# Convolution planes stored by row of blocks, border copies of the rows in use only, and an fp8 cast on GpSimd instead of VectorE

### What is the reference?

```python
V = _conv1x1(x, Wv, bv)
QK = _conv1x1(x, Wqk, bqk)
... # windows, softmax(q k + bias + mask) v, back to the image: out
Vp = jnp.pad(V, ((0, 0), (0, 0), (2, 2), (2, 2)), mode='reflect')
conv = lax.conv_general_dilated(Vp, Wdw, (1, 1), 'VALID', feature_group_count=C, dimension_numbers=('NCHW', 'OIHW', 'NCHW'))
conv = conv + bdw[None, :, None, None]
return _conv1x1(conv + out, Wp, bp)
...
x = x + _L0_conv_ref(_ln_c(x), ...)
t = _to_tokens(x)
t = t + _L0_ffn_ref(_ln_t(t), ...)   # relu(q_acc(q_mul(h) W1 + b1)), then W2: q_mul rounds to fp8
```

### What does the change do?

`v_own` was laid out channel by channel (a plane of 6 rows of 17 blocks, 102 elements, per channel). Now it is laid out row by row: each of the 6 rows holds 96 channels of 17 blocks, and a row is 1633 elements long. A border copy of a chunk before was one run of 2431 elements (9724 bytes) per partition; now it is one run of 408 elements (1632 bytes) per partition and row in use, so 4 rows in a plain band and 5 in the last. In the last band the copies from the row below are split in two, so that a chunk has 20 copies instead of 14. The views of the matmuls, of the evictions and of the mixed edges follow; a V tile that crosses a row end is stored by two ScalarE instructions instead of one. Apart from that, the cast to `z8` moves from VectorE to GpSimd, ahead of GpSimd's last residual; VectorE no longer waits for its own relu there.

```diff
--- before.py
+++ after.py
@@ -33,8 +33,9 @@
 MAIN_WRAP = -(-(WROWS + 1) * NB // UNIT)
 UNITS, UNITS_WRAP = MAIN_UNITS + EDGE_UNITS, MAIN_WRAP + EDGE_UNITS
 UNITS_CORE = PLAIN * UNITS + UNITS_WRAP
-SLOTS = NB * (WROWS + 2)
+ROW = C * NB + 1
 PAD = 32
+AREA = 9792
 
 KEY_RUNS = ((1, 2, 6, 2, 4), (0, 0, 2, 2, 8), (0, 0, 2, 0, 2), (1, 2, 6, 0, 2), (0, 6, 8, 0, 8), (1, 2, 6, 4, 8))
 FIRST_ROWS, OUTER, LAST_ROWS = 8, 20, 32
@@ -60,8 +61,8 @@
         conv_halo = sb("conv_halo", [128, C, 64])
 
         win = sb("win", [C + 1, (WROWS + 1) * NB, 128])
-        v_own = sb("v_own", [128, PAD + C * SLOTS + PAD])
-        area = sb("area", [128, C * SLOTS])
+        v_own = sb("v_own", [128, PAD + (WROWS + 2) * ROW + PAD])
+        area = sb("area", [128, AREA])
         kept = sb("kept", [128, 5600])
         wqk_s = sb("wqk_s", [C + 1, 2 * C])
         wv_s = sb("wv_s", [C + 1, C])
...
...
@@ -263,35 +264,37 @@
         def halo_copies(w):
 
             own, other, side = 64 * w, 64 * (1 - w), 1 if w else -1
-            yield own, own + LAST_ROWS, -NB
-            yield own + 16, own + FIRST_ROWS, NB
-            yield own + 32, other + OUTER, side
-
-        def copy_borders(eng, w):
+            yield own, own + LAST_ROWS, 16, -1, 0
+            yield own + 16, own + FIRST_ROWS, 16, 1, 0
+            yield own + 32, other + OUTER, 16, 0, side
+            yield own + 48, other + LAST_ROWS, 4, -1, side
+            yield own + 52, other + OUTER, 4, 1, side
+            yield own + 56, other + LAST_ROWS + 12, 4, -1, 0
+            yield own + 60, other + FIRST_ROWS + 8, 4, 1, 0
+
+        def border_copies(wrap):
+
+            return 20 if wrap else 14
+
+        def copy_borders(eng, w, wrap):
 
             for k in range(2):
                 eng.wait_ge(s_st[k], 16 * UN // 2)
             for c0 in range(0, C, CHUNK):
-                a, n = SLOTS * c0 + NB, SLOTS * CHUNK - NB
-                for to, of, shift in halo_copies(w):
-                    eng.dma_start(view(area, a, 16, (1, n), at=to), view(v_own, PAD + a + shift, 16, (1, n), at=of)
-                                  ).then_inc(s_halo[c0 // CHUNK], 16)
-                for to, of, shift in corner_copies(w):
-                    eng.dma_start(view(area, a, 4, (1, n), at=to), view(v_own, PAD + a + shift, 4, (1, n), at=of)
-                                  ).then_inc(s_halo[c0 // CHUNK], 16)
-
-        def corner_copies(w):
-
-            own, other, side = 64 * w, 64 * (1 - w), 1 if w else -1
-            yield own + 48, other + LAST_ROWS, side - NB
-            yield own + 52, other + OUTER, side + NB
-            yield own + 56, other + LAST_ROWS + 12, -NB
-            yield own + 60, other + FIRST_ROWS + 8, NB
+                for to, of, parts, down, side in halo_copies(w):
+
+                    def copy(row, source, rows):
+                        eng.dma_start(view(area, ROW * row + NB * c0, parts, (ROW, rows), (1, NB * CHUNK), at=to),
+                                      view(v_own, PAD + ROW * source + NB * c0 + side, parts, (ROW, rows), (1, NB * CHUNK),
+                                           at=of)).then_inc(s_halo[c0 // CHUNK], 16)
+                    copy(0, 1 + down, WROWS if wrap and down == 1 else rows_of(wrap))
+                    if wrap and down == 1:
+                        copy(WROWS, 0, 1)
 
         def conv_tile(n):
 
             r, g = divmod(n, 4)
-            return view(v_own, PAD + NB * (1 + r) + 1 + 4 * g, 128, (1, 4), (SLOTS, C))
+            return view(v_own, PAD + ROW * (1 + r) + 1 + 4 * g, 128, (1, 4), (NB, C))
 
         @block.sync
         def _(sp):
@@ -326,7 +329,7 @@
 
             def body(band, wrap, nxt):
                 sp.wait_ge(s_ve, units_of(wrap))
-                copy_borders(sp, 0)
+                copy_borders(sp, 0, wrap)
                 sp.wait_ge(s_arrived, 4)
                 sp.sem_clear(counted)
                 sp.sem_clear(s_arrived)
@@ -440,14 +443,16 @@
                 return last
 
             def body(band, wrap, nxt):
-                nb, units = NB * rows_of(wrap), units_of(wrap)
+                rows, units = rows_of(wrap), units_of(wrap)
+                nb = NB * rows
                 pe.wait_ge(s_ve, units)
                 qk(0)[1].then_inc(s_qk0, 1)
 
                 groups = channel_groups(nb)
 
                 def out_of(g, k, w):
-                    return ps[64 * w:64 * w + 64, CONV_BANKS[g % 6], nb * k:nb * k + nb]
+                    return ps[64 * w:64 * w + 64, CONV_BANKS[g % 6], nb * k:nb * k + nb].rearrange(
+                        "p (r b) -> p r b", b=NB)
 
                 def from_own(g):
                     c0, n = groups[g]
@@ -456,17 +461,17 @@
                     for k in range(n):
                         for w in range(2):
                             mm(out_of(g, k, w), conv_own[:, c0 + k, 64 * w:64 * w + 64],
-                               view(v_own, PAD + SLOTS * (c0 + k) + NB, 128, (1, nb)), start=(k == 0), stop=False)
+                               view(v_own, PAD + ROW + NB * (c0 + k), 128, (ROW, rows), (1, NB)), start=(k == 0), stop=False)
 
                 def from_halo(g):
                     c0, n = groups[g]
                     for chunk in range(C // CHUNK):
                         if c0 <= CHUNK * chunk <= c0 + n:
-                            pe.wait_ge(s_halo[chunk], 16 * 14)
+                            pe.wait_ge(s_halo[chunk], 16 * border_copies(wrap))
                     for k in range(n):
                         for w in range(2):
                             last = mm(out_of(g, k, w), conv_halo[64 * w:64 * w + 64, c0 + k, :],
-                                      view(area, SLOTS * (c0 + k) + NB, 64, (1, nb), at=64 * w), start=False,
+                                      view(area, NB * (c0 + k), 64, (ROW, rows), (1, NB), at=64 * w), start=False,
                                       stop=(k == n - 1))
                     last.then_inc(s_cv, 1)
 
@@ -639,17 +644,19 @@
                 act.wait_ge(s_v, u + 1)
                 edge, first, n = unit_of(u, wrap)
 
-                def part(a, parts, offset):
-                    return copy(view(v_own, PAD + first + offset, parts, (SLOTS, C), (1, n), at=a),
-                                ps[a:a + parts, bank, 0:C * n].rearrange("p (b c) -> p c b", b=n))
-                if edge and wrap:
-                    for a, offset in ((0, SLOTS), (32, 0), (64, SLOTS), (96, 0)):
-                        last = part(a, 32, offset)
-                elif edge:
-                    part(0, 128, 0)
-                    last = part(0, 128, NB * (WROWS + 1))
+                def put(t, row, b, n):
+                    return copy(view(v_own, PAD + ROW * row + b, 128, (NB, C), (1, n)),
+                                ps[:, bank, C * t:C * (t + n)].rearrange("p (b c) -> p c b", b=n))
+                if edge:
+                    last = put(0, 0, first, n)
+                    if not wrap:
+                        last = put(0, WROWS + 1, first, n)
                 else:
-                    last = part(0, 128, NB)
+                    row, b = divmod(first, NB)
+                    head = min(n, NB - b)
+                    last = put(0, 1 + row, b, head)
+                    if head < n:
+                        last = put(head, 2 + row, 0, n - head)
                 last.then_inc(s_ve, 1)
 
             for c in range(0, C, CHUNK):
@@ -673,7 +680,7 @@
 
             def body(band, wrap, nxt):
                 act.wait_ge(s_ve, units_of(wrap))
-                copy_borders(act, 1)
+                copy_borders(act, 1, wrap)
 
                 act.wait_ge(s_qk0, 1)
                 copy(q_s, ps[0:C, qk_bank(0), :], SCALE)
@@ -850,13 +857,14 @@
                 groups = channel_groups(nb)
                 for g, (c0, n) in enumerate(groups):
                     dve.wait_ge(s_cv, g + 1)
-                    v.tensor_copy(view(v_own, PAD + SLOTS * c0 + NB, 128, (SLOTS, n), (1, nb)),
-                                  ps[:, CONV_BANKS[g % 6], 0:n * nb].rearrange("p (c b) -> p c b", c=n)).then_inc(s_ce, 1)
+                    v.tensor_copy(view(v_own, PAD + ROW + NB * c0, 128, (NB, n), (ROW, rows), (1, NB)),
+                                  ps[:, CONV_BANKS[g % 6], 0:n * nb].rearrange("p (c r b) -> p c r b", c=n, r=rows)
+                                  ).then_inc(s_ce, 1)
                 dve.wait_ge(s_ce, len(groups))
 
                 def slot(row, b, *dims):
-                    return view(v_own, PAD + NB * (1 + row) + b, 128, (SLOTS, C), *dims)
-                mixes = [(slot(0, NB - 1, (NB, rows)), slot(0, 0, (NB, rows)), 12)]
+                    return view(v_own, PAD + ROW * (1 + row) + b, 128, (NB, C), *dims)
+                mixes = [(slot(0, NB - 1, (ROW, rows)), slot(0, 0, (ROW, rows)), 12)]
                 if wrap:
                     mixes.append((slot(WROWS - 1, 1, (1, NB - 1)), slot(WROWS, 1, (1, NB - 1)), 14))
                 for m, (own, more, col) in enumerate(mixes):
```

(15 more changed lines are left out.)

### What did one profiled run look like?

The page is one execution under the profiler, slowest core; times in us unless marked ns, Lnnn a source line. Parts: engine busy times, 40 slices in busy tenths (PEclk is TensorE's granted clock), DMA queues, the critical chain, the costliest instruction groups (busy, mean ns, idle before and its releaser), DMA issues. The chain is left out here.

```text
span 1088.2 us, 34753 instructions; the slowest of 8 cores (1062.6 to 1088.2 us)
## 1 busy us (share of the span) xinstructions
PE 833.8 (77%) x13965; PEld 643.0 (59%) x13965; DVE 752.8 (69%) x2481; ACT 604.6 (56%) x1223; POOL 494.4 (45%) x451
## 2 busy tenths in 40 slices
PE   0775888888776588888877578888877667898875
PEld 0654766666555476666655466666655456666653
DVE  0282278999982157999986157899998014469997
ACT  0184057878652037878754037978754102678874
POOL 4151035666661025666664025566665100356675
PEclk9998789999976779999988789999985678879997
DMA  9535511112124711112113811112122460001111
GB/s 285 159 95 88 114 53 46 55 51 68 46 66 78 121 50 45 53 46 67 52 60 72 140 57 46 53 46 68 53 64 76 72 114 16 17 17 46 45 46 58
DMA packets 39011, 76.33 MB, mean 70 GB/s; under 512 B 6784, under 2 KB 35656, under 8 KB 36288
## 3 DMA queue, kind: packets, MB, share of 16 engines
q1 hardware_dynamic: 35649, 54.67, 19.1%
q10 hardware_dynamic: 3200, 19.40, 7.7%
HBM read 41.55 MB, written 12.58 MB: 50 GB/s over the span
## 5 line engine op out<-in xcount | busy, mean ns | idle before, releaser
L611 ACT ACTIVATE kept<-ps 64x256 f32<-64x256 f32 (+3 forms) x384 | 187.8, 489 | 244.4 <-issue 131.0
L611 ACT ACTIVATE area<-ps 128x384 f32<-128x384 f32 (+4 forms) x449 | 222.4, 551 | 169.0 <-PE ps L601 69.0
L950 POOL TENSOR_TENSOR small<-small,power 128x4 f32<-128x4 f32 (+3 forms) x109 | 142.2, 1305 | 104.5 <-DVE small L768 102.2
L853 DVE COPY v_own<-ps 128x476 f32<-128x476 f32 (+2 forms) x58 | 37.9, 657 | 183.1 <-PE ps L468 183.1
L980 POOL TENSOR_TENSOR area<-area 128x768 f32<-128x768 f32 x64 | 94.2, 1473 | 135.4 <-DVE area L888 135.4
L774 DVE TENSOR_SCALAR area<-kept,meanvar,small 128x96 f32<-128x96 f32 x315 | 130.3, 468 | 0.1
L931 DVE TENSOR_SCALAR area<-area,cols 128x512 f16<-128x512 f16 x192 | 122.4, 691 | 0.2 <-ACT area L611 0.2
L371 PE MATMUL ps<-wv_s,win 97*64 97x96 f32 x1428 | 94.1, 281 | 26.0 <-ACT win L611 23.6
L468 PE MATMUL ps<-area,conv_halo 64*64 64x68 f32 (+1 forms) x1536 | 66.6, 245 | 57.7 <-DMA area<-v_own 57.7
L1001 POOL TENSOR_TENSOR area<-area 128x384 f32<-128x384 f32 x64 | 58.5, 913 | 109.9 <-DVE area L939 109.9
L881 DVE TENSOR_TENSOR area<-ps,table 128x384 f32<-128x384 f32 x144 | 66.2, 506 | 52.3 <-PE ps L438 50.0
(11 more groups left out here) (73 smaller groups left out, 1624.8 us busy)
## 6 DMA issues: line engine op xcount, KB each, us to landing
kept<-in_xr SPq DMA_DIRECT2D x93, 192.0 KB, 2.4
area<-in_xw SPq DMA_DIRECT2D x64, 192.0 KB, 2.4
out<-area SPq DMA_DIRECT2D x64, 192.0 KB, 1.9
area<-v_own SPq DMA_DIRECT2D x48, 151.9 KB
area<-v_own ACTq DMA_DIRECT2D x48, 151.9 KB
conv_own<-in_own ACTq DMA_DIRECT2D x4, 1536.0 KB, 16.8
conv_halo<-in_halo ACTq DMA_DIRECT2D x4, 768.0 KB, 29.1
area<-v_own SPq DMA_DIRECT2D x64, 38.0 KB
```

What stands on the lines that cost most here:

```text
L611: return nc.scalar.activation(o, i, ACT.Copy, scale=scale)
L950: gp.tensor_tensor(small[:, k, 2, lo:hi], small[:, k, 1, lo:hi], power[:, lo:hi], ALU.pow).then_inc(s_rl, 1)
```

### How fast was the old version?

| | |
|---|---|
| time, median of 3 (lowest to highest) | 1086.23 us (1085.3 to 1089.08) |
| the profiled execution: time, span of its slowest core | 1090.0 us, 1088.2 us |
| spans of the 8 cores | 1062.6 to 1088.2 us |
| busy: PE, DVE, ACT, POOL | 833.8 (77%), 752.8 (69%), 604.6 (56%), 494.4 (45%) us |
| border copies, all bands | 96 of 151.9 KB and 128 of 38.0 KB |

### Did it help?

The edit saved 8.3% of the run time.

The changed kernel took 998.59 us (median) against 1085.76 us: a ratio of 0.9172 (95% interval 0.9115 to 0.9229). One of its four runs (1021.1 us) was in the chip's slower state, with a granted clock of 0.83 to 0.85 on cores 4 to 7, and is left out of the ratio. The forecast was 1034 us, at the lowest 1008.

A forecast was written before the change was run, and what follows sets the result against it. VectorE (19.66 of 20 us busy) was taken to bound the steady steps, border copies the convolution stages. Terms: -31 + 6 - 31 + 4 = -52 us, thus 1034 us, range 1008 to 1068.

The forecast's parts named there:

- two mechanisms: Cast moved off VectorE shortens the steady steps; border copies carrying fewer rows cut TensorE's waits in the convolution stages, -31 us.
- The steady steps of the plain bands: Three plain bands: cast off VectorE takes 0.75 us off each of about 42 steady steps, -31 us.
- The last band: Last band's steps: VectorE has no 1.91 us of normalising, so GpSimd with the cast becomes the limit, +6 us.
- The convolution stages of the plain bands: Copies carry 4 rows of 6, ending 13 us earlier at the same rate; 9 us taken for each band.
- The last band's convolution stage: Last band's border copies carry 5 rows of 6; 4 us gained there, out of TensorE's 57.7 us of waits.
- Matmuls over rows and split stores of V: Matmuls over rows of 17 blocks and split stores of V cost +4 us.
- the extra costs: The +4 us given to matmuls over rows of 17 blocks and split stores of V.

### Why the direction was right and the size too small

The change made the kernel faster by 87 us (1085.76 to 998.59; 89 us in the mean span of the eight cores); the forecast was 52 us. Its two mechanisms held. With the cast's move alone the kernel took 1043.66 us against 1090.07, a ratio of 0.956: the move takes 0.96 us of work a step off VectorE, which bounds the steps (19.66 of 20 us busy). With the new layout and copies alone it took 1043.95 us, a ratio of 0.957: they cut what the border copies move while TensorE waits for them (57.7 us of waits before, 17.1 after, on core 4). The forecast's sum was wrong in these terms:

- **The steady steps of the plain bands: near the forecast by chance.** The forecast took 0.75 us off each of about 42 steps, 31 us; it kept 0.2 us of the cast's 0.96 back, since GpSimd would hold up the subtraction ahead of the exponential. The step fell by 0.96 us (mean of the ten steps of three bands on eight cores), so nothing of that came: GpSimd's cast took 1.51 us where 1.7 was estimated, and GpSimd, 17.4 of 20 us busy, kept up. But these are 30 steps and not 42, and they gave 28.9 us.

- **The last band: wrong sign, and the largest miss.** The forecast added 6 us there: VectorE has no 1.91 us of normalising to do, so its step is shorter, and GpSimd with the cast would become the limit. GpSimd did become the limit (18.95 of 20 us busy), yet the ten steps became 9.2 us shorter. The step that failed is the comparison of the two engines' steps. The forecast's own numbers give no loss: 10.41 - 1.91 = 8.50 us for VectorE's step before, with the cast in it, against 8.4 us of work for GpSimd after. Measured, VectorE's step before was longer, 8.9 us, and GpSimd's operations after took less, 7.7 us a step (its reciprocal roots 1.01 us there instead of 1.65); the step became 8.2 us. Ten times this difference is 7 of the 9.2 us. The other 2 are the first of the ten steps, which lasted 11 to 12.3 us on five of the eight cores before and on none after; why was not traced. In the last band of before, core 0, VectorE was busy nearly all the time (the third of the five engines):

```profile
1000.00:1020.00 20.00, 17.71 (x308) 12.88 (x305) 19.59 (x50) 17.14 (x36) 13.59 (x14) 1.00 0.17 53
```

  Part of that is waiting for GpSimd. The three relus in the timeline of the changed kernel, core 0, at a time when GpSimd is idle beside them (its operations end at 287.93 and begin at 289.81 us), and then in the last band of before, core 4:

```profile
287.10 0.83 POOL L1001 TENSOR_TENSOR kept<-area,small 128x384 fp8e5<-128x384 f32 x1
...
288.88 0.87 DVE L939 TENSOR_SCALAR area<-area,cols 128x512 f16<-128x512 f16 x3
...
289.81 1.52 POOL L1007 CAST area<-area 128x1536 fp8e5<-128x1536 f16 x1 [1.88 <-DVE area L939]
```

```profile
1011.32 1.18 POOL L987 TENSOR_TENSOR area<-area,v_own 128x384 f32<-128x384 f32 x1
1011.37 3.02 DVE L931 TENSOR_SCALAR area<-area,cols 128x512 f16<-128x512 f16 x3
...
1012.46 0.88 POOL L991 TENSOR_TENSOR area<-area,meanvar 128x384 f32<-128x384 f32 x1
...
1013.42 0.83 POOL L997 TENSOR_TENSOR kept<-area,small 128x384 fp8e5<-128x384 f32 x1
```

  That is 3.02 us against 0.87. Over ten steps of before the three relus took 2.36 us a step in the first plain band and 2.98 to 3.12 in the last (cores 0, 1 and 4), which is one reason why the step was longer than its 8.50 us. The Trainium skill, "SBUF — State Buffer", section "Who interferes with whom", says that such a VectorE operation can take the ports that it shares with GpSimd, and that whoever issues first then has them for the whole instruction while the other is blocked; the trace agrees, as the relus end just after the last of GpSimd's operations (1014.39 and 1014.25 us). With the cast put back on VectorE in the last band alone its ten steps took 89.3 us instead of 81.8, so the cast's move shortens that band although GpSimd becomes its limit (18.95 of 20 us busy).

- **The drains: not told apart from the steady steps.** After the last tile of a plain band 9 or 14 more steps run for the FFN of the last tiles and the next band's blocks. They shrank by 11.1 us in the three plain bands (170.9 to 159.8), with the cast's move alone by 9.3, with the layout alone not at all. In the trace of before, core 0, ten of a plain band's sixteen casts stand in the ten steady steps and six in the drain, so the drain's gain is 0.62 us for each cast that left VectorE. Steps and drains of the plain bands gave 40.0 us where the forecast had 31; 42 steps at 0.96 us would have been 40.3. So the term, steps and drains together, was 9 us too small, about what the 0.2 us kept back in each step comes to. The last band's drain also lost six casts from VectorE and stayed at 35.9 us; what bounds it was not traced.

- **The convolution stages of the plain bands: right cause, 10 us short.** The forecast took 9 us a band where the bytes alone would have given 13, expecting the six times shorter runs to be slower. They were not: the stages fell by 11.2, 13.0 and 12.4 us. With a copy of unread rows added, so that the short runs moved as many bytes as the long ones had, the stages came back by 9.6, 9.8 and 8.7 us. While SyncE issued its border copies in the three plain stages of core 0, the short runs of that run moved 152, 129 and 157 GB/s with the DMA engines 73 to 87% busy; the long ones of before had moved 138, 119 and 136 with 79 to 90%. So the bytes not moved made most of the gain. The Trainium skill, "DMA: Bandwidth & Descriptors", section "Why small descriptors are slow (HBM only)", says that transfers within SBUF don't pay the penalty of short pieces; for runs of 1632 bytes the trace agrees. Doubling the number of copies at the same bytes added 12 to 15 us a plain stage, which put it back where it had been before the change (48.9, 51.9 and 47.9 us against 45.6, 52.8 and 46.8), at 0.78 us a copy on a queue (second stage, core 0). So the change kept its gain because it cut the bytes and left 14 copies a chunk. A plain band of the changed kernel, 23 to 29 us for 28 issues of SyncE's queue on cores 0 and 4 with the DMA engines 62 to 69% busy, is not far above 28 x 0.78 = 22 us; from here, fewer copies should give more than fewer bytes, which was not tried.

- **The last band's convolution stage: 1.4 us instead of 4.** The forecast had its copies end earlier, with 5 rows of 6 to move. Their issue ended later, for a queue now has 40 copies to issue instead of 28: on core 0 SyncE's queue took 31.2 us before (859.67 to 890.89) and 36.9 after, on core 4 27.9 and 37.1. The first and last of before on core 0, and those after:

```profile
859.67 2.48 SPq L277 DMA_DIRECT2D area<-v_own  x3
...
885.69 5.20 SPq L280 DMA_DIRECT2D area<-v_own  x4
```

```profile
787.01 36.90 SPq L287 DMA_DIRECT2D area<-v_own  x40
```

  On the four cores where the stage had been short (1, 3, 5 and 7, 48.9 to 49.7 us) it grew, by 0.8 to 3.5 us; on the other four (53.1 to 60.4 us) it fell, by 1.6 to 9.5 us. There the bytes had bound it: on core 4 of before TensorE stood still for five us while the DMA engines were fully busy (the last column but one):

```profile
866.00:871.00 5.00, 0.00 (x0) 0.00 (x0) 0.00 (x0) 0.00 (x0) 0.00 (x0) 0.67 1.02 142
```

  Where TensorE waits little, its own pace sets most of the stage: on core 1 of before it went through its groups one after another, about every 2.07 us (the matmuls of the copied borders):

```profile
876.30 1.10 PE L468 MATMUL ps<-area,conv_halo 64*64 64x85 f32 x24
878.48 1.10 PE L468 MATMUL ps<-area,conv_halo 64*64 64x85 f32 x24
880.55 1.10 PE L468 MATMUL ps<-area,conv_halo 64*64 64x85 f32 x24
882.61 1.10 PE L468 MATMUL ps<-area,conv_halo 64*64 64x85 f32 x24
```

  The matmuls over rows of 17 blocks came at the same pace after the change (2.07 to 2.08 us a group, core 0).

- **Matmuls over rows and split stores of V: next to nothing.** The forecast added 4 us; the setup, which stores V by the new layout, grew by 0.7 us, and a whole store of V on ScalarE (128x384) took 539 ns on average instead of 571 (core 0).

Of the 37 us between the forecast and the 89 us of the mean spans, the last band's steps are 15, the steps and drains of the plain bands 9, the convolution stages 7, the extra costs 3, and the first steps of the bands, which no term covered, 2.5.

### What carries over to other kernels?

Copies that stand between two stages cost by their bytes and by their number: cut the bytes by a layout in which the part in use is contiguous, but keep the number of copies, since each cost 0.78 us of its queue here when there were many. In the last band more copies with fewer bytes took longer to issue, 36.9 us instead of 31.2. When an operation is moved off the busiest engine, count every stretch in which that engine's order sets the pace, fills and drains and shorter last rounds too. Busy time of VectorE beside GpSimd can be waiting: compare an operation's length with and without GpSimd at work before taking it for work.

### What did the runs show of the hardware?

- Border copies within SBUF in runs of 1632 bytes (and some of 1600) moved 129 to 157 GB/s on core 0 with the DMA engines 73 to 87% busy, those in runs of 9724 bytes 119 to 138 GB/s with 79 to 90% (plain stages, equal bytes).
- With 56 copies on each of two queues, a border copy cost 0.78 us of SyncE's queue with the DMA engines 44% busy; the issue took about 0.7 us whether the copy carried 13 or 51 KB.
- GpSimd cast 1536 fp16 elements per partition to fp8 in 1.51 us, 0.98 ns an element.
- Three VectorE relus on fp16 (128x512 each) took 0.87 us alone and 3.02 us beside three GpSimd operations that took 2.89 us together.
